# A two-layer decoder kernel with LayerNorm statistics, ternary quantising and the cross attention's subtraction scheduled as single steps

**Trace summary.** How to read it: one execution, slowest core, us unless ns; L and a number is a source line. 1 busy time by engine, 2 the same in 40 slices (tenths; PEclk the granted TensorE clock), 3 DMA queues, 4 the chain that set the end, 5 groups by cost and what they waited for, 6 DMA issues and landing times. The chain is left out here.

```text
span 2794.6 us, 41968 instructions
## 1 busy us (share of the span) xinstructions
PE 2300.2 (82%) x15458; PEld 1357.9 (49%) x15518; DVE 1944.9 (70%) x4990; ACT 1405.2 (50%) x2817; POOL 668.2 (24%) x844
## 2 busy tenths in 40 slices
PE   7797789968899776788778967887988889879877
PEld 4343345535455333445345544554555455646555
DVE  2744767687477887576955669667766776678677
ACT  4355343434534433343546556754766476757531
POOL 0010002000022002220013322344543444435322
PEclk9898799989999888898899989998999989999999
DMA  6545221202502103311041121211221212311000
GB/s 182 117 109 127 53 69 36 56 24 56 136 23 62 34 15 74 92 30 41 9 87 25 46 49 25 66 36 47 57 53 31 51 27 55 55 30 34 9 1 15
DMA packets 102671, 149.62 MB, mean 54 GB/s; under 512 B 11962, under 2 KB 90146, under 8 KB 95842
## 3 DMA queue, kind: packets, MB, share of 16 engines
q1 hardware_dynamic: 102466, 146.94, 22.6%
HBM read 97.88 MB, written 49.02 MB: 53 GB/s over the span
## 5 line engine op out<-in xcount | busy, mean ns | idle before, releaser
L1916 ACT ACTIVATE prob<-bank 128x512 f32<-128x512 f32 x576 | 323.8, 602 | 337.3 <-PE bank L996 188.9
L1954 ACT ACTIVATE prob<-prob 128x512 f32<-128x512 f32 x576 | 342.5, 633 | 141.2 <-DVE prob L1499 140.3
L1445 DVE CUSTOM_DVE_ANT_0 bank<-bank,mask_qk 128x128 f32<-128x128 f32 (+3 forms) x512 | 244.1, 505 | 94.6 <-PE bank L979 93.4
L979 PE MATMUL bank<-SK,SQ 102*128 102x512 bf16 (+3 forms) x768 | 217.6, 356 | 82.2 <-DVE row_max L1445 19.7
L2186 POOL TENSOR_TENSOR prob<-prob,Y 128x256 f32<-128x256 f32 (+1 forms) x320 | 210.2, 668 | 313.2 <-ACT prob L1954 308.7
L1187 PE MATMUL bank<-arena 128*128 128x385 f32 (+2 forms) x576 | 223.6, 513 | 24.4 <-DMA arena<-A_dram 17.4
L996 PE MATMUL bank<-SQ,SK 105*128 105x512 bf16 (+3 forms) x768 | 225.7, 342 | 21.8 <-DVE row_max L1449 7.0
L1216 PE MATMUL bank<-arena 128*128 128x256 f32 (+2 forms) x880 | 238.4, 396 | 4.7 <-ACT arena L2058 4.7
L1499 DVE TENSOR_SCALAR prob<-bank 128x512 int32<-128x512 int32 x288 | 192.6, 681 | 49.0 <-PE bank L1066 47.6
L1066 PE MATMUL bank<-SQ,SK 96*128 96x512 bf16 (+3 forms) x768 | 189.5, 338 | 34.7 <-DVE prob L1499 18.0
L1272 PE MATMUL bank<-arena 128*128 128x352 f32 x512 | 188.1, 499 | 17.7 <-ACT arena L1851 14.8
(11 more groups left out here) (224 smaller groups left out, 4505.7 us busy)
## 6 DMA issues: line engine op xcount, KB each, us to landing
qk_dram<-qk_parts SPq DMA_DIRECT2D x128, 192.0 KB, 2.8
SQ<-qk_dram SPq DMA_DIRECT2D x32, 384.0 KB
SK<-qk_dram SPq DMA_DIRECT2D x32, 384.0 KB
SQ<-qk_dram SPq DMA_DIRECT2D x32, 256.0 KB
SK<-qk_dram SPq DMA_DIRECT2D x32, 256.0 KB
A_dram<-arena SPq DMA_DIRECT2D x48, 154.0 KB
VO_dram<-arena SPq DMA_DIRECT2D x48, 154.0 KB
arena<-A_dram SPq DMA_DIRECT2D x4, 1232.0 KB, 12.4
```

The costliest lines, as they stand in the source:

```text
L979: e.matmul(bank[:, 0:width], SQ[s][0:MAX_ROW, h, t * P:(t + 1) * P], SK[s][0:MAX_ROW, h, k0:k0 + width], start=True, stop=True).then_inc(r ...
L1445: masked = e.tensor_tensor_reduce(bank[:, 0:width], bank[:, 0:width], mask_qk[:, HALF - width:HALF], 1.0, NEG, ALU.add, ALU.max, to)
L1916: e.activation(prob[number % NPROB][:, :], bank[:, :], ACT.Exp).then_inc(scalar_emptied, 1)
L1954: e.activation(pr, pr, ACT.Square, bias=EPS_POW / 2, scale=0.5).then_inc(squared, 1)
```

**Old kernel.**

| what | value |
|---|---|
| median of 3 runs | 2796.06 us (2794.24 to 2796.11) |
| profiled execution, its own time | 2795.88 us |
| its span in the profile | 2794.6 us |
| TensorE (PE) busy | 2300.2 us, 82% |
| VectorE (DVE) busy | 1944.9 us, 70% |
| ScalarE (ACT) busy | 1405.2 us, 50% |
| GpSimd (POOL) busy | 668.2 us, 24% |
| mean granted TensorE clock | 0.92 |
| chain that ended last | PE 13%, DVE 12%, ACT 7%, POOL 3%, issue 2% of the span |

**Reference program.**

```python
x = x + softmax(q @ k.T / 4 + alibi, causal) @ v @ w_proj.T      # layer 0: 16 heads of 16
x = x + softmax(q @ k_ctx.T / 8) @ v_ctx @ Wo + bo               # cross, 16 heads, 77 keys
x = x + bitlinear(silu(bitlinear(n, w_gate)) * bitlinear(n, w_up), w_down)   # 1024 hidden
x = x + power_retention(n, W)     # layer 1: scores squared, gated decay, normalised
x = x + cross(n, ctx)             # 8 heads
x = x + fp4_linear(silu(fp4_linear(n, w_gate)) * fp4_linear(n, w_up), w_down)  # 704 hidden

def _layernorm(x):  return (x - mean(x)) / sqrt(var(x) + 1e-5)
def _act_quant(x):                # in bitlinear, for each token
    scale = 127.0 / clip(max(abs(x)), 1e-05)
    return clip(round(x * scale), -128.0, 127.0) / scale
```

**Patch.** The statistics become steps of one tile or one operation of the chain each (`ln`), made by `statistics_steps`. The first-norm statistics are spread over the first half of the stage beside them, at 350 a step; the cross-norm ones follow `x_begin` at 8000/21 a step; the feed-forward ones are put out a few at a time between the dense pieces. Streams use two sets of scratch in place of one. The ternary quantising of a hidden tile is five steps of 250. `x_shift`, the subtraction of the maximum, follows the next group's maximum. `yT` is issued ahead of the projection of the pair before. The last dense stream begins at 1.04 in place of 0.98. The diff, cut to its core:

```diff
@@ -103,6 +104,12 @@
+def statistics_steps(s, l, b, first, end, cost):
+    for i in range(end - first + 1 + LN_CHAIN):
+        yield ("ln", s, l, b, first, end, i), cost
...
@@ -225,13 +232,15 @@
         if n == 2 * BATCH * NG - 1:
-            yield ("x_stats", 1, n // NG % BATCH, half * TPB, (half + 1) * TPB), 0
+            yield from statistics_steps("x", 1, n // NG % BATCH, half * TPB, (half + 1) * TPB, 0)
 def out_projection_steps(b):
-    for t in range(0, NT, 2):
-        yield ("yT", b, t), 0
-        yield ("proj", b, t), 2000
+    for t in range(0, NT + 2, 2):
+        if t < NT:
+            yield ("yT", b, t), 300
+        if t:
+            yield ("proj", b, t - 2), 1700
...
@@ -249,11 +258,11 @@
     if b + 1 < BATCH:
-        yield ("stats_a", *((0, b + 2) if b + 2 < BATCH else (1, 0))), 0
         yield from values_steps(0, b + 1)
         yield from merged((exponentials_steps(n + NG), EXPS, 0.0, 1.0), (maxima_steps(n + NG + 1), MAXIMA, 0.25, 0.85),
-                          (out_projection_steps(b), OUT, 0.10, 0.60))
+                          (out_projection_steps(b), OUT, 0.10, 0.60),
+                          (statistics_steps("a", *((0, b + 2) if b + 2 < BATCH else (1, 0)), 0, NT, 350), 21 * 350, 0.0,0.5))
     else:
...
@@ -262,8 +271,8 @@
     yield from merged((maxima_steps(0), MAXIMA, 0.40, 0.75), (values_steps(0, 0), VALUES, 0.0, 1.0))
-    yield ("stats_a", 0, 1), 0
-    yield from merged((exponentials_steps(0), EXPS, 0.0, 1.0), (maxima_steps(1), MAXIMA, 0.0, 0.85))
+    yield from merged((exponentials_steps(0), EXPS, 0.0, 1.0), (maxima_steps(1), MAXIMA, 0.0, 0.85),
+                      (statistics_steps("a", 0, 1, 0, NT, 350), 21 * 350, 0.0,0.5))
...
@@ -276,7 +285,7 @@
         if g == 0 and b < BATCH - 1:
-            yield ("stats_a", 1, b + 1), 0
+            beside.append((statistics_steps("a", 1, b + 1, 0, NT, 350), 21 * 350, 0.0,0.5))
         if g == 1 and b < BATCH - 1:
...
@@ -345,8 +354,14 @@
                 yield ("x_score", l, b, t, i), 1300
+                if i and not is_last(l, b):
+                    yield ("x_shift", l, b, t, i - 1), 0
         elif stage == 3:
-            yield ("x_score", l, b, t, len(GROUPS[l]) - 1), 1300
+            last = len(GROUPS[l]) - 1
+            yield ("x_score", l, b, t, last), 900
+            if not is_last(l, b):
+                yield ("x_shift", l, b, t, last - 1), 400
+                yield ("x_shift", l, b, t, last), 0
             if is_last(l, b):
...
@@ -374,7 +389,8 @@
             if stage == 3:
-                yield ("b_quant", b, t), 0
+                for i in range(5):
+                    yield ("b_quant", b, t, i), 250
                 if t == NT - 1 and b >= 2:
...
@@ -418,14 +434,21 @@
     cross, ffn = cross_pieces(l, b), (ffn1_pieces if l else ffn0_pieces)(b)
-    group = 2 if last else 4
+    group, waiting = 2 if last else 4, []
     def pieces(t, stage):
+        if waiting and stage < 18:
+            for _ in range(4 if last else 2):
+                if waiting:
+                    yield (waiting.pop(0)), 60
         if stage < 10:
             if t % group == group - 1:
-                yield ("f_begin" if l else "b_begin", b, t + 1 - group, t + 1), 300
+                parts = [step for step, _ in statistics_steps("b", l, b, t + 1 - group, t + 1, 0)]
+                waiting.extend(parts[group + 1:])
+                for step in parts[:group + 1]:
+                    yield step, 60
             if t == NT - 1 and not last:
...
@@ -436,7 +459,8 @@
     if not last:
-        yield ("x_begin", l, b), START_COST
+        yield ("x_begin", l, b), 0
+        yield from statistics_steps("c", l, b, 0, NT, START_COST / 21)
     if (l, b) == (1, 0):
...
@@ -469,15 +493,15 @@
             phases.append((second_layer_steps(b), round1, dense_steps(1, b - 1), cross1 + ffn1))
-    order = [("stats_a", 0, 0)] + [step for step, _ in merged((front_steps(0, 0), FRONT0, 0.0, 1.0), (fold_steps(0, 0, 3), 3 * FOLD, 0.0, 1.0))]
+    order = [step for step, _ in statistics_steps("a", 0, 0, 0, NT, 0)] + [step for step, _ in merged((front_steps(0, 0), FRONT0, 0.0, 1.0), (fold_steps(0, 0, 3), 3 * FOLD, 0.0, 1.0))]
     order += [("load", 0), ("load", 1)] + [step for step, _ in fold_steps(0, 3, 3)]
                                          (dense_steps(1, BATCH - 2), cross1 + ffn1, 0.0, 1.05),
-                                         (dense_steps(1, BATCH - 1), cross1 + ffn1, 0.98, 1.7))]
+                                         (dense_steps(1, BATCH - 1), cross1 + ffn1, 1.04, 1.76))]
     for t in (0, TPB):
-        assert order.index(("x_stats", 1, BATCH - 1, t, t + TPB)) < order.index(("x_norm", 1, BATCH - 1, t))
+        assert order.index(("ln", "x", 1, BATCH - 1, t, t + TPB, TPB + LN_CHAIN)) < order.index(("x_norm", 1, BATCH - 1, t))
     return [s for s in order if s[0] != "pause"]
...
@@ -643,8 +669,12 @@
         tern_scale = sb("tern_scale", [P, 3])
-        ln_stats, ln_t, ln_v = sb("ln_stats", [P, NT, 6]), sb("ln_t", [P, NT]), sb("ln_v", [P, NT])
-        stats_mem = {s: (ln_stats, sb(f"ln_mv_{s}", [P, NT, 2]), sb(f"ln_y_{s}", [P, NT]), ln_t, ln_v) for s in "abc"}
+        scratch_a, scratch_bc = [(sb(f"ln_stats_{s}", [P, NT, 6]), sb(f"ln_t_{s}", [P, NT]), sb(f"ln_v_{s}", [P, NT]))
+                                 for s in ("a", "bc")]
+        stats_mem = {}
+        for s, (stats, tmp, v) in (("a", scratch_a), ("b", scratch_bc), ("c", scratch_bc)):
+            stats_mem[s] = stats, sb(f"ln_mv_{s}", [P, NT, 2]), sb(f"ln_y_{s}", [P, NT]), tmp, v
+        stats_mem["x"] = stats_mem["a"]
         xn_a = [sb(f"xn_a{i}", [P, 2, C]) for i in range(2)]
...
@@ -1324,41 +1360,45 @@
-            def layer_norm_stats(b, s, first=0, end=NT):
+            def ln(s, l, b, first, end, i):
                 y, tmp, v = y[:, first:end], tmp[:, first:end], v[:, first:end]
-                for t in range(first, end):
-                    st = e.bn_stats(stats[:, t, :], X[:, b, t, :])
-                note(st)
-                after()
-                for t in range(first, end):
-                    ag = e.bn_aggr(mv[:, t, :], stats[:, t, :])
-                note(ag)
-                after()
-                note(e.tensor_scalar(v[:, :], mv[:, first:end, 1:2].rearrange("p t o -> p (t o)"), EPS_LN, None, ALU.add))
                 yi, vi = y[:, :].bitcast(I32), v[:, :].bitcast(I32)
-                after()
-                note(e.tensor_scalar(yi, vi, 1, None, ALU.logical_shift_right))
-                after()
-                note(e.tensor_scalar(yi, yi, -1.0, RSQRT_BITS, ALU.mult, ALU.add))
-                for _ in range(3):
-                    after()
-                    note(e.tensor_tensor(tmp[:, :], y[:, :], y[:, :], ALU.mult))
-                    after()
-                    note(e.scalar_tensor_tensor(tmp[:, :], tmp[:, :], -0.5, v[:, :], ALU.mult, ALU.mult))
-                    after()
-                    note(e.scalar_tensor_tensor(y[:, :], tmp[:, :], 1.5, y[:, :], ALU.add, ALU.mult))
-                for t in range(first, end):
-                    stats_end[s, t] = own[0]
+                tiles, k = end - first, i - (end - first)
+                if i == 0:
+                    x_ready(go, s, l, b, end)
+                if i < tiles:
+                    op = e.bn_stats(stats[:, first + i, :], X[:, b, first + i, :])
+                else:
+                    go.wait_ge(dve_own, ln_done[s])
+                    if k == 0:
+                        for t in range(first, end):
+                            op = e.bn_aggr(mv[:, t, :], stats[:, t, :])
+                    elif k == 1:
+                        op = e.tensor_scalar(v[:, :], mv[:, first:end, 1:2].rearrange("p t o -> p (t o)"), EPS_LN, None,
+                                             ALU.add)
+                    elif k == 2:
+                        op = e.tensor_scalar(yi, vi, 1, None, ALU.logical_shift_right)
+                    elif k == 3:
+                        op = e.tensor_scalar(yi, yi, -1.0, RSQRT_BITS, ALU.mult, ALU.add)
+                    elif k % 3 == 1:
+                        op = e.tensor_tensor(tmp[:, :], y[:, :], y[:, :], ALU.mult)
+                    elif k % 3 == 2:
+                        op = e.scalar_tensor_tensor(tmp[:, :], tmp[:, :], -0.5, v[:, :], ALU.mult, ALU.mult)
+                    else:
+                        op = e.scalar_tensor_tensor(y[:, :], tmp[:, :], 1.5, y[:, :], ALU.add, ALU.mult)
+                note(op)
+                ln_done[s] = own[0]
+                if k == LN_CHAIN:
+                    for t in range(first, end):
+                        stats_end[s, t] = own[0]
-            def stats_a(l, b):
-                x_ready(go, l, b)
-                layer_norm_stats(b, "a")
...
@@ -1599,10 +1628,18 @@
                 note(e.tensor_reduce(mx[:, h0:h0 + n], sc, op=ALU.max, axis=AX.X))
-                after()
+                if is_last(l, b):
+                    after()
                 if is_last(l, b):
```

(79 more changed lines are left out.)

**Forecast.** PE was taken to set the pace, busy 2300.2 of 2794.6 us, with part of its 494 us idle winnable. The terms 14 + 16 + 12 - 8 = 34 us less gave 2762; the forecast was 2764 us, range 2733 to 2805.

**After the run.** Change in run time: -0.23%.

The changed kernel takes 2789.55 us (median of 20 runs, 2780.77 to 2796.98) beside 2795.81 us before: ratio 0.9977, 95% interval 0.9969 to 0.9986. That is 6 us less (4 to 9 by the interval), where 32 were forecast. The profiled execution after took 2787.26 us, with a span of 2786.0 us.

The account below looks back on a forecast made before the run.

Parts of the forecast that it names:

- Turning one pair ahead of the projection: At the projection: most of PE's 18.0 us wait for ScalarE's copy of turned outputs gets hidden, 14 us won.
- Quantising in five steps: In layer 0's feed-forward stage: about half of 31.3 us of waits behind the gate and up product goes, 16 us won.
- Statistics in single steps: LayerNorm statistics: PE lacks about 1.6 us in each of two burst windows; spreading them wins 12 us over all.
- two windows: Two bursts of statistics with PE busy 8.29 of 12 and 2.50 of 5 us, each about 1.6 us below its mean share.
- Streams shifted against each other and the last one late: New step costs shift the two streams and the last dense stream begins later, some 5 us of tail; 8 us taken back.
- The subtraction as a step of its own: Subtraction of the maximum made a separate step: put at nothing.
- The strongest way to the other side: Shifted costs and late last stream leave attention or last tiles unaccompanied, waits merely move: 2812 us; slower by over 0.2%, chance 0.15.

**Why the prediction was right in direction and wrong in size.**

The forecast was 2764 us, 32 less than before, in a range of 2733 to 2805. The kernel took 2789.55 us, 6 less (4 to 9). The main cause of the small gain is that taking the LayerNorm statistics apart loses time in layer 1, where its attention runs beside its own dense work. With the statistics of these rounds and of the last one put back into bursts, at their old places and costs, the kernel took 2760.87 us, ratio 0.9860 to the kernel before where the changed kernel has 0.9977. That is 33 us (26 to 40).

The forecast was a sum of four terms.

- Turning one pair ahead of the projection, 14 us. The wait fell as said, from 18.0 to 3.6 us. With the turning put back alone the wait was 15.5 us and the kernel went from ratio 0.9977 to 1.0009, so the part is worth 9 us (3 to 14). The mechanism is right; 14 lies at the upper end of what was measured.
- Quantising in five steps, 16 us. With the burst put back alone, cost and all, the ratio is again 1.0009, so this is worth 9 us (5 to 13). The waits of TensorE behind the product of layer 0's gate are 32.7 us with the burst and 22.3 with the steps, so 10.4 us of waiting went there and not 16; and the down projection of layer 0 waits 31.7 us for its turned input instead of 25.2, and a quantised tile now comes 0.34 us later. This second side was not in the sum.
- Statistics in single steps, 12 us won. This is the step that failed, in its sign. With all statistics as bursts the kernel took 2777.89 us, ratio 0.9928, so spreading them costs 14 us (7 to 21). That is a difference of two larger numbers: from bursts everywhere to bursts in layer 1 alone the ratio falls from 0.9928 to 0.9860, 19 us (10 to 28) won where layer 0's statistics and those of the round between the layers are spread, and the 33 us lost where layer 1's are. The prediction read two windows, both from layer 1, in which TensorE was short of work by 1.6 us, and put the steps' price at nothing. The first of them held two bursts, not one, and beside three other bursts of the same trace TensorE was busy all the time (one is shown below the list). At the first window the wait behind the bursts did go, 3.9 us; but the spread chain ended later, and TensorE waited 4.8 us for the tile normalised with it.
- Streams shifted against each other and the last one late, 8 us taken back. What was tried of it showed no loss: with the new cost of the statistics added to the attention stream's total in the layer-1 rounds the ratio was 0.9974, with the last stream at its old start 0.9969, and the intervals of both (0.9961 to 0.9988 and 0.9954 to 0.9984) hold the changed kernel's 0.9977. With the late start the tail behind the last attention is 12 us longer and the stretch ahead of it 10 us shorter. The new cost of quantising wasn't tried alone.

The kernel before at a burst of four tiles' statistics that starts at 1854.4 us, PE busy 5.00 of 5 us:

```profile
1854.00:1859.00 5.00, 5.00 (x51) 3.19 (x50) 4.53 (x22) 2.15 (x5) 2.43 (x3) 1.00 0.01 3
```

The measured terms, 9 + 9 - 14 = 4 us, come close to the 6 us measured, but each of the three measured is uncertain by 4 to 7 us. The subtraction as a step of its own was put at nothing and wasn't tried alone. That the direction came out right is in part luck: the two parts that won are little more than what the third, forecast as a gain, lost.

How the loss in layer 1 comes about is shown in part. In the first round, 300 us before and 311 after, VectorE, ScalarE and GpSimd are busy within 2.3 us of what they were. TensorE waits 14.8 us for GpSimd's products where it waited 4.8, and 11.6 us for ScalarE's copies of turned inputs where it waited 2.8. Its idle time grew by 4.3 us in sum, since other waits fell, and its busy time by 6.7 us, at a granted clock of 0.93 and not 0.96. In the second round, 302 us before and 310 after, the whole loss is idle time, 10.3 us more at the same clock of 0.94. With layer 1's bursts back, the rounds take 298 and 297 us, and in the first the two waits are 4.5 and 2.8 us and TensorE is busy 256.4 us, as before the change. The longest wait, 8.3 us, is a chain of the gate's cumulative sum and a tile's rounding on VectorE, which GpSimd waited for, and TensorE behind it.

A rival would be that any change of the list moves the time by this much. Against it stands that the two rounds grew by 10 to 16 and by 8 us in each of the five kernels that have the changed kernel's statistics in layer 1, and by no more than 5 us, or shrank, in the two with bursts there. But the kinds of statistics don't add up: putting one kind back at a time gave 13 us faster (those of the first norm) and 18 us slower (those ahead of the feed-forward network), against 33 faster for all. So the loss has no fixed price for each kind of step. The traces fit the reading that it depends on which chains meet in the fixed order, but which of these meetings carry how much stays open.

The strongest way to the other side, 2812 us, had two halves. That the shifted costs leave a stream unaccompanied didn't show. That the waits merely move to other steps did come, in layer 1, and cost more than the prediction's sum allowed for.

**What to carry to other kernels.**

Where every engine walks one fixed list, breaking a burst up is not a gain by itself: it moves all steps behind it, and a wait saved at one place comes back where two dependent chains now meet. Judge such a change stage by stage with milestones (the same instruction's end in both traces), and keep it only in the stages that gain: here that was 39 us won instead of 6. Take a second trace before trusting a milestone: here two traces of the same work were 8 us apart at 1433 us. A wait in a table of waits is not yet a gain; here the two parts that took 11.9 and 10.4 us of waiting from their places gave 9 us each, and the third took away waits of 3.9 and 2.9 us at two places and put 4.8 and 4.7 us in their place. And when a burst is split, look at who waits for its last step: that one now comes later.

**What the hardware showed.**

One idle stretch of PE of 8.3 us was followed by 10 us at a granted clock of 0.50 with PE 94% busy. Over a round of 311 us the clock was 0.93 instead of 0.96, and PE's busy time was 6.7 us longer with 4.3 us more idle time (48.1 us, before 43.8). In the next round the clock stayed at 0.94 although PE's idle time grew by 10.3 us. So in these two rounds the sum of the idle time doesn't tell the clock.

The statistics of one tile take the same time in a burst and alone, but the short operations of the chain show as longer when they stand among others. First an operation of the chain, before and after:

```profile
L1346 DVE TENSOR_TENSOR ln_t<-ln_y_b 128x4 f32<-128x4 f32 (+1 forms) x54 | 9.6, 178 | 1.9
```

```profile
L1387 DVE TENSOR_TENSOR ln_t_bc<-ln_y_b 128x4 f32<-128x4 f32 (+1 forms) x54 | 15.7, 291 | 1.4
```

Then the statistics of a tile, after:

```profile
L1373 DVE BATCH_NORM_STATS2 ln_stats_bc<-X 128x6 f32<-128x256 f32 x120 | 42.4, 411 | 0.1
...
L1373 DVE BATCH_NORM_STATS2 ln_stats_a<-X 128x6 f32<-128x256 f32 x72 | 27.9, 412 | 0.0
```

Each of these takes 411 to 412 ns, as against 410 before; their busy sum goes from 65.9 to 70.3 us. In a burst they overlap a little, as the timeline of the kernel before shows, where eight of 410 ns, 3.28 us one after the other, took 2.70 us:

```profile
1769.97 2.70 DVE L1331 BATCH_NORM_STATS2 ln_stats<-X 128x6 f32<-128x256 f32 x8
```

All groups that make statistics add up to 155.9 us before, 178.2 us after, and 156.0 us with all bursts put back. VectorE as a whole is nevertheless busy 1934.0 us where it was 1944.9, as its operations overlap more: their durations add up to 2189 us before and 2203 after.
